# Graph kernel: in the convolution's filter, ScalarE reads the first filter's PSUM twice and VectorE adds in SBUF

## The diff under test

ScalarE reads each first-filter bank twice: Abs as before, and Relu of z + bf1 into the buffer of soft values. VectorE then adds the logarithm to it in SBUF, in place. The Relu waits for s_w, until the second filter has read that buffer two half steps back. TensorE refills the first filter's banks once the last Relu has read them (s_act), without a wait for VectorE. The constant bf1 no longer has to be passed through the second filter into filter_bias, so a small matmul and two small VectorE operations of the setup go.

```diff
--- before.py
+++ after.py
@@ -764,13 +762,16 @@
                     act.wait_ge(s_z, k * 2 + (j + 1))
                     act.wait_ge(s_soft, k * 2 + (j + 1))
                     nc.scalar.activation(abs_z[:, j, :], ps_z[j], ACT.Abs, bias=bf1[:, 0:1]).then_inc(s_act, 1)
+                    if k >= 2:
+                        act.wait_ge(s_w, k * 2 + (j - 3))
+                    nc.scalar.activation(soft_halves[k % 2][:, j, :], ps_z[j], ACT.Relu, bias=bf1[:, 0:1]).then_inc(s_act, 1)
 
             def softplus_logs(k):
                 for j in range(2):
-                    act.wait_ge(s_act, k * 6 + (2 + j))
+                    act.wait_ge(s_act, k * 8 + (2 + 2 * j))
                     nc.scalar.activation(abs_z[:, j, :], abs_z[:, j, :], ACT.Exp, scale=-1.0).then_inc(s_act, 1)
                 for j in range(2):
-                    act.wait_ge(s_act, k * 6 + (4 + j))
+                    act.wait_ge(s_act, k * 8 + (6 + j))
                     nc.scalar.activation(abs_z[:, j, :], abs_z[:, j, :], ACT.Ln, bias=half_col[:, 0:1],
                                          scale=0.5).then_inc(s_act, 1)
 
@@ -911,8 +911,6 @@
                         link(nc.vector.tensor_scalar(masks[:, :, t], types, float(t), None, ALU.is_equal))
 
                 begin_chain(s_bias_split)
-                dve.wait_ge(s_bias_passed, 1)
-                link(nc.vector.tensor_tensor(filter_bias[:, :], filter_bias[:, :], ps_bias, ALU.add))
                 for rest, parts in ((bias[:, :], bias_parts), (filter_bias[:, :], filter_parts)):
                     for i in range(3):
                         link(nc.vector.tensor_copy(parts[0:1, i, :], rest))
@@ -1384,9 +1382,8 @@
             def soft_half(k, h):
                 for j in range(2):
 
-                    dve.wait_ge(s_act, k * 6 + (6 + j))
-                    nc.vector.scalar_tensor_tensor(out=soft_halves[h][:, j, :], in0=ps_z[j], scalar=bf1_below[:, 0:1],
-                                                   in1=abs_z[:, j, :], op0=ALU.max, op1=ALU.add).then_inc(s_soft, 1)
+                    dve.wait_ge(s_act, k * 8 + (8 + j))
+                    nc.vector.tensor_tensor(soft_halves[h][:, j, :], soft_halves[h][:, j, :], abs_z[:, j, :], ALU.add).then_inc(s_soft, 1)
 
             def spread_half(it, h):
 
@@ -1635,7 +1632,6 @@
                 pe.wait_ge(s_x_in[last_column // X_COLS], 16)
                 turn_nodes(m, m, buf_x)
             pe.wait_ge(s_const_in, CONSTANTS * 16)
-            nc.tensor.matmul(ps_bias, bf1[:, :], wf2[:, :], start=True, stop=True).then_inc(s_bias_passed, 1)
 
             def transform(rnd):
                 def transform_block(n, j):
@@ -1830,7 +1826,8 @@
             def filter_in(k, h, f_count):
 
                 pe.wait_ge(s_f_in[h], f_count)
-                pe.wait_ge(s_soft, k * 2 + SLOT2)
+                if not isinstance(k, int) or k:
+                    pe.wait_ge(s_act, k * 8 - 3)
                 for part in range(2):
                     cols = slice(part * WIDE // 2, (part + 1) * WIDE // 2)
                     for j in range(2):
```

More of the change, by code:

```diff
@@ L162, in gnn_program @@
         bf1 = sb("bf1", [P, 1])
-        bf1_below = sb("bf1_below", [P, 1])
         wf2 = sb("wf2", [P, D])
@@ L284, in gnn_program @@
         ps_part = ps_b[3][:, WIDE - P - 1:WIDE - P]
-        ps_bias = ps_b[2][0:1, 0:D]
         s_range_in, s_edges_in, s_const_in = sem("range_in"), sem("edges_in"), sem("const_in")
@@ L291, in gnn_program @@
         s_range_out, s_range_back = sem("range_and_short_rows_stored"), sem("range_back")
-        s_parts_in, s_bias_split, s_bias_passed = sem("bias_rows_in"), sem("bias_split"), sem("first_bias_through_second_filter")
+        s_parts_in, s_bias_split = sem("bias_rows_in"), sem("bias_split")
         s_bn, s_bn_sd = [sem(f"bn_step_{i}") for i in range(2)], sem("bn_sd")
@@ L422, in _ @@
                 if rnd == 0:
-                    sp.wait_ge(s_bias_split, 11)
+                    sp.wait_ge(s_bias_split, 10)
                     for rows, parts in ((bias_rows, bias_parts), (filter_rows, filter_parts)):
@@ L896, in set_up @@
                 link(nc.vector.memset(half_col[:, :], 0.5))
-                link(nc.vector.tensor_scalar(bf1_below[:, :], bf1[:, :], -1.0, None, ALU.mult))
                 link(nc.vector.memset(zero_col[:, :], 0.0))
@@ L1813, in _ @@
                 if rnd == 0:
-                    pe.wait_ge(s_setup, RANGE_LINKS + 30)
+                    pe.wait_ge(s_setup, RANGE_LINKS + 29)
                     pe.wait_ge(s_parts_in, 96)
```

## What the kernel has to compute

```python
def ssp(x):
    return jax.nn.softplus(x) - LOG2
...
W_ij = ssp(f_ij[:, 0, :] @ Wf1 + bf1) @ Wf2 + bf2
W_ij = W_ij * f_ij_cutoff
x_ij = h[idx_j] * W_ij
out = jax.ops.segment_sum(x_ij, idx_i, num_segments=x.shape[0])
return ssp(out @ Wo1 + bo1) @ Wo2 + bo2
```

## Baseline

| what | value |
|---|---|
| median of 3 runs | 7575.77 us (7567.07 to 7582.54) |
| the profiled execution's own time | 7576.1 us |
| its span | 7574.2 us |
| TensorE busy | 4119.9 us, 54% |
| VectorE busy | 3930.9 us, 52% |
| ScalarE busy | 1418.2 us, 19% |
| GpSimd busy | 4592.3 us, 61% |
| mean granted TensorE clock | 0.731 |

### Its profile

The page is one execution under the profiler, slowest core; times in us unless marked ns, Lnnn a source line. Parts: engine busy times, 40 slices in busy tenths (PEclk is TensorE's granted clock), DMA queues, the critical chain, the costliest instruction groups (busy, mean ns, idle before and its releaser), DMA issues. The chain is left out here.

```text
span 7574.2 us, 76890 instructions
## 1 busy us (share of the span) xinstructions
PE 4119.9 (54%) x22648; PEld 3370.9 (45%) x22648; DVE 3930.9 (52%) x7203; ACT 1418.2 (19%) x3513; POOL 4592.3 (61%) x4789
## 2 busy tenths in 40 slices
PE   6443233333336444333333335666678888788888
PEld 3233222223333333222223334555567777677776
DVE  4554444333234677666655665333345555555578
ACT  2000000000001100000000002444444434444313
POOL 4666666666665666666666664666655555555523
PEclk8676666665557776666665667766778888988899
DMA  7211111111224311111111222222245555555577
GB/s 253 84 47 47 47 46 46 47 46 51 57 58 151 105 47 47 47 46 46 47 47 55 83 80 86 89 88 90 91 136 169 169 166 170 165 170 166 170 234 225
DMA packets 448916, 760.17 MB, mean 100 GB/s; under 512 B 106558, under 2 KB 208512, under 8 KB 447778
## 3 DMA queue, kind: packets, MB, share of 16 engines
q1 hardware_dynamic: 297924, 433.80, 18.6%
q0 software_dynamic: 150592, 321.58, 14.1%
HBM read 542.21 MB, written 212.75 MB: 100 GB/s over the span
## 5 line engine op out<-in xcount | busy, mean ns | idle before, releaser
L604 POOL DMA_INDIRECT edge_rows<-messages,msg_idx x1472 | 1401.5, 952 | 647.4 <-issue 429.3
L665 POOL DMA_INDIRECT sorted_rows<-edge_rows,msg_idx x784 | 757.6, 966 | 574.7 <-DVE edge_rows L1454 361.0
L665 POOL DMA_INDIRECT sorted_rows<-buf_a,msg_idx x784 | 757.6, 966 | 552.0 <-DVE buf_a L1454 318.4
L1668 PE MATMUL banks<-w_types,h_stage 128*128 128x512 f32 x320 | 298.9, 1033 | 1329.0 <-ACT h_stage L724 1079.4
L604 POOL DMA_INDIRECT buf_x<-messages,msg_idx x747 | 713.6, 955 | 389.9 <-issue 215.1
L604 POOL DMA_INDIRECT buf_a<-messages,msg_idx x747 | 711.7, 953 | 381.0 <-issue 215.3
L1851 PE MATMUL banks<-work,buf_a 128*128 128x128 f32 x5640 | 827.4, 312 | 115.8 <-issue 75.9
L1851 PEld LDWEIGHTS banks<-work,buf_a 128*128 128x128 f32 x5640 | 796.2, 226 | 155.1 <-issue 146.6
L1876 PE MATMUL banks<-wf,work 128*128 128x128 f32 x3136 | 617.1, 335 | 201.6 <-issue 194.5
L1077 DVE TENSOR_TENSOR buf_a<-buf_a,banks 128x128 f32 x371 | 106.2, 286 | 1139.5 <-remote 1070.2
L1668 PEld LDWEIGHTS banks<-w_types,h_stage 128*128 128x128 f32 x320 | 72.7, 283 | 1371.0 <-ACT h_stage L724 1108.4
(11 more groups left out here) (212 smaller groups left out, 7296.2 us busy)
## 6 DMA issues: line engine op xcount, KB each, us to landing
buf_a<-sorted_rows SPq DMA_DIRECT2D x705, 288.0 KB
messages<-work SPq DMA_DIRECT2D x196, 320.0 KB
buf_a<-dst_rows SPq DMA_DIRECT2D x198, 256.0 KB
buf_a<-in_attr SPq DMA_DIRECT2D x198, 128.0 KB
buf_a<-h_in SPq DMA_DIRECT2D x396, 64.0 KB
edge_rows<-messages,msg_idx POOLq DMA_INDIRECT x1472
sorted_rows<-edge_rows,msg_idx POOLq DMA_INDIRECT x784
sorted_rows<-buf_a,msg_idx POOLq DMA_INDIRECT x784
```

Of the source, the lines that this page charges most:

```text
L604: nc.gpsimd.indirect_dma_start(gathered[p][h][:, t, :], None, source, bass.IndirectOffsetOnAxis(ap=msg_idx[:, half * HALF_TILES + t:half * ...
L665: nc.gpsimd.indirect_dma_start(sorted_rows, bass.IndirectOffsetOnAxis(ap=places[:, column:column + 1], axis=0), msg_halves[2 * u + h][:, t ...
L1668: nc.tensor.matmul(ps_raw[:, 0:WIDE], h_stage[:, t % 2, :], w_types[p][:, 0:WIDE], start=True, stop=True)
```

## On the chip

Change in run time: +0.19%.

The change took 7586.77 us (median of 34 runs, 7568.18 to 7611.12) against 7572.57 us for the kernel before (median of 35 runs, 7561.41 to 7584.77). The ratio is 1.0019, with a 95% interval of 1.0013 to 1.0025: 14.2 us slower. The traced execution of the change has a span of 7572.3 us, near the low end of its runs, and 1.9 us under the traced span of before. So one trace against the other doesn't show the 14 us; it shows where work and waits moved.

The account below looks back on a forecast made before the run. The prediction took GpSimd's feeding, not its own work, to bound the kernel. From 7576 us it took off 35 us for the bank release and 14 us for VectorE, added 25 us for ScalarE: 7552 us, range 7480 to 7630 us.

Parts of the forecast that it names:

- The earlier release of the banks: TensorE's 148.0 us wait for VectorE before the next first filter goes; a quarter counted, 35 us gained.
- A shorter VectorE instruction: VectorE's L1388, about 702 ns, loses its PSUM operand: 0.14 us less a half step, half counted, 14 us gained.
- the prediction's premise that what feeds GpSimd counts: GpSimd idles 416.7 us before one buffer's scatters, 248.0 us behind VectorE's multiplication, so its feeding counts, not its own work.
- Two more ScalarE reads: ScalarE's added first-filter bank reads cost 1.3 us a half step, 256 us in all; a tenth counted, 25 us lost.
- The strongest way to the other side: ScalarE is the slowest feeder, 0.4 of its 256 us counts: 7629 us; slower by over 0.2% had chance 0.28.

## Looking back

### Why the prediction was wrong

The prediction said 7552 us, faster by 24 us than the 7576 us it started from. The kernel came out 14.2 us slower than the kernel before, at 7586.77 us (ratio 1.0019, 1.0013 to 1.0025). That this lies within the stated range of 7480 to 7630 us is owed to the range's width; the direction was wrong.

**The main cause.** The wait that the change was thought to remove was nearly all slack, and what it added was not. TensorE's wait for the first filter's banks went from 148.0 us behind VectorE to 131.5 us behind ScalarE's Relu. What was added is 231.4 us of ScalarE work, and 36 us of GpSimd work in longer scatters (776.5 + 775.1 against 757.6 + 757.6 us). A kernel that had only these two additions and the shorter VectorE add, with the banks freed late and no wait for Relu, took 13.4 us more than before (1.0019, 1.0009 to 1.0028); on the same chip the change took 10.6 us more (1.0012, 1.0003 to 1.0021). On that chip the additions are thus enough for the loss. On the two faster chips, where the change or its near relatives cost 22 to 39 us, that kernel did not run, and the rest of the loss there has no cause shown.

**The earlier release of the banks: minus 35 us expected.** This step failed. The prediction took TensorE's 148.0 us of waiting for VectorE, and counted a quarter of it as time on the path, although it had found that half steps (1,024 edges each) without a disturbance had 2 us to spare against GpSimd's scatters, which argued for nothing rather than for a quarter. It also took for granted that a bank freed by ScalarE is freed without a wait, while Relu stands behind ScalarE's own idle time (147.5 us that no instruction in the trace accounts for, and 23.9 us behind the second filter). And it left out who waits for the first filter: ScalarE's Abs, the first to read its result, waited 21.9 us for it before and 1.2 us after. Three pairs of kernels, each pair on one chip, bear on the release:

- With the ScalarE reads and two SBUF operands in both, TensorE waited 187.2 us for VectorE with the banks freed late, and 5.5 us for Relu with the banks freed early and Relu in a buffer of its own. The second was 6.5 us faster, not told from zero.
- The change was 2.9 us faster than the kernel with only the two additions and late banks, not told from zero.
- The change was 9.7 us faster than a kernel with late banks and the logarithm in PSUM. This one stands out of the noise, as eight of the change's 11 runs lie below all 11 of the other, but two things differ in it.

In none of the pairs is the release the only difference (the first drops Relu's wait with it, the second adds that wait), and none comes near 35 us.

**A shorter VectorE instruction: minus 14 us expected.** The prediction put a tenth off the instruction for losing its PSUM operand. The time did fall, from 0.70 to 0.65 us, so 0.10 us a half step and not 0.14, but not for that reason: the old instruction with its PSUM operand moved to SBUF still took 745 ns, and the new add with one operand in PSUM took 687 ns. The fall came with the simpler operation, an add of two tensors in place of a maximum and an add. The new add's mean record is 691 ns. The Trainium skill, "VectorE: DVE Perf Modes", section "The TRN2 errata", gives (N+151)/0.96 ns for an fp32 tensor_tensor add, 691 ns at 512 elements, and the trace agrees.

The step also put a side effect at nothing: with both operands in SBUF the add lengthens scatters that run beside it, one of them to 1.46 us beside neighbours of 0.97 us. Moving only one operand of the old instruction from PSUM to SBUF did the same (mean 996 ns against 966, longest 1.49 us). With one operand back in PSUM, twice, the mean was 966 ns. The Trainium skill, "SBUF — State Buffer", section "Who interferes with whom", says that a VectorE instruction with two SBUF inputs contends with a GpSimd instruction that reads SBUF, and the traces agree, since these scatters take their indices from a tile in SBUF. The same section of the Trainium skill infers that a tensor_tensor should leave descriptor generation alone; for these indirect DMAs the measured lengthening of 0.5 us decides against that.

**How much that contention costs.** By itself nothing that can be told from zero: 4.1 us, 1.0005 (0.9996 to 1.0014), although GpSimd worked 46 us longer; it waited 329.1 and 260.1 us for VectorE before the scatters of its two buffers and could put the work there. This bears out the prediction's premise that what feeds GpSimd counts, and not its own work. The contention is not needed for a loss either: the kernel with the logarithm in PSUM had scatters of 966 ns, and with the ScalarE reads, Relu's wait and a late release it took 1.0024.

**Two more ScalarE reads: plus 25 us expected.** The prediction put a tenth of 256 us on the path. The busy time grew by 231.4 us, and a kernel with the reads and the shorter add, and neither the early release nor two SBUF operands, took 6.2 us more (1.0008, 0.9999 to 1.0016). That is less than the 25 us. Beside the other parts of the change, every kernel with the reads was slower than before by 0.12 to 0.51%. The strongest way to the other side, that ScalarE is the slowest feeder and 0.4 of its new work counts, had the right sign but asked for 7629 us, 56 us slower; the largest loss of any kernel with the reads was 38.7 us.

**The sum, corrected.** For the release 3 to 10 us gained, for ScalarE's reads 6.2 us and for two SBUF operands 4.1 us lost; of these only the 10 us is told from zero, and they add up to 7 us slower at most. The two additions together, on the slowest chip, cost 13.4 us. The measured 14.2 us lies within the interval of the last (7 to 21 us, 0.09 to 0.28% of 7588.9 us), though it was not measured on that chip.

**What stays open.** How the loss is divided between ScalarE's work, the scatters and Relu's wait isn't settled: their differences are near 0.1% and so are the intervals, and the parts were measured on different chips. On one of the faster chips the two additions cost 6.2 and 4.1 us one at a time, while the two kernels that had both cost 32.2 and 38.7 us; where the other 20 us and more come from was not found. Nor was why the change cost 0.44% on one chip and 0.12% on another. The waits that no instruction accounts for, 6 to 10% of the chain, are there in every kernel, and their cause was not tried.

### What to carry to other kernels

A wait that a change removes is worth its time only if work further on is then earlier at the end. Look first at who waits for the engine that waits: here TensorE waited 148 us, and the first reader of its result 21.9 us for it. A cheap test is a buffer that removes the wait altogether; here it cut a wait of 187 us to 5.5 us, and the median moved by 6.5 us. When an engine other than the one freed takes over a hand-over, look at what that engine itself waits for. And when VectorE's operands move from PSUM to SBUF beside indirect DMAs of GpSimd, count longer descriptor work there, and don't read a chain through an engine as proof that its work sets the time: in one kernel 18.9% of a stretch's chain ran through ScalarE's filter work, and it took 1.0008 of the time before.

### What the runs showed of the hardware that was not expected

- One VectorE operand moved from PSUM to SBUF lengthens an indirect scatter beside it from 0.97 us to as much as 1.49 us; the VectorE add itself takes 0.69 us either way (687 ns with one operand in PSUM, 691 ns with both in SBUF), and the old max-and-add 0.74 us either way. Over 1,568 scatters the means are 966 ns in the three kernels where that instruction has one operand in PSUM, and 989 to 996 ns where both are in SBUF.
- The kernel before takes 7490.5, 7497.5, 7572.6 and 7588.9 us in the four sets of runs, 1.3% from end to end, and the ratio of the same change moved from 1.0012 to 1.0044 with it. Differences of a tenth of a per cent hold only within one chip.
